# Folding most of a bitonic sort's sign inversions into the exchanges behind them, in a four-layer graph network

**Trace summary.** One profiled execution on the slowest core, in us unless ns is written; L12 is line 12 of the kernel. 1 busy time (PEld: TensorE's weight loads), 2 busy tenths in 40 slices (PEclk: granted clock), 3 DMA queues, 4 the chain that ended last, 5 costly groups with the idle time before them and its releaser, 6 DMA issues.

```text
span 3824.1 us, 61878 instructions
## 1 busy us (share of the span) xinstructions
PE 2790.9 (73%) x17675; PEld 2068.5 (54%) x17675; DVE 2206.9 (58%) x7969; ACT 2101.8 (55%) x4876; POOL 1645.2 (43%) x1679
## 2 busy tenths in 40 slices
PE   7467777787778876625565555565556799999998
PEld 7345566666566665624444444444445466666665
DVE  5558998889889887625555555555556322221111
ACT  3046888788888875305776767676768211111111
POOL 0356666666666554156665656665563000000000
PEclk9779999999999998757877877777788899999999
DMA  2755787878777776533333333333332455565553
GB/s 58 125 138 141 209 225 220 222 221 228 221 221 221 219 216 169 167 86 99 107 114 105 112 106 107 115 111 110 106 107 102 189 202 202 202 218 197 193 197 141
DMA packets 468736, 616.55 MB, mean 161 GB/s; under 512 B 66950, under 2 KB 364990, under 8 KB 455593
## 3 DMA queue, kind: packets, MB, share of 16 engines
q1 hardware_dynamic: 367599, 442.54, 36.6%
q0 software_dynamic: 53472, 109.46, 12.4%
q10 hardware_dynamic: 47322, 60.48, 4.5%
HBM read 411.17 MB, written 201.05 MB: 160 GB/s over the span
## 4 chain that ended last, share of the span: by engine, by line
PE 38%; DVE 25%; issue 12%; ACT 10%; another core or an unknown queue 9%; DVEq 2%; DMA 2%; ACTq 1%; SPq 1%; POOL 0%; POOLq 0%
PE bank L2641 20%; ACT arena L2077 4%; DVE acc L1099 3%; DVE acc L1350 3%; PE bank L2435 3%; ACT arena L2067 2%; DVE arena L1106 2%; PE bank L2732 2%; PE bank L2387 2%; PE bank L2379 2%; PE bank L2671 2%; PE bank L2694 2%; PE bank L2672 2%; DVE arena L736 2%
## 5 line engine op out<-in xcount | busy, mean ns | idle before, releaser
L2775 POOL DMA_INDIRECT arena<-gat_table,pick x816 | 823.3, 1009 | 546.4 <-PE bank L2368 311.8
L2775 POOL DMA_INDIRECT arena<-message_table,pick x816 | 788.7, 967 | 493.7 <-issue 215.8
L2077 ACT ACTIVATE arena<-arena 128x257 bf16<-128x257 f32 x1250 | 572.9, 514 | 1.6 <-DMA arena<-row_starts 1.6
L1350 DVE TENSOR_TENSOR acc<-acc,bank 128x128 f32 x816 | 232.4, 285 | 562.1 <-remote 320.6
L2067 ACT CAST arena<-bank 128x512 bf16<-128x512 f32 x625 | 362.1, 580 | 316.7 <-remote 251.7
L2694 PE MATMUL bank<-arena 128*128 128x128 f32 x1632 | 377.4, 339 | 38.7 <-DMA arena<-message_table,pick 19.0
L2641 PE MATMUL bank<-arena 128*128 128x384 bf16 x2401 | 402.7, 327 | 3.3 <-DVE arena L1442 3.3
L2641 PE MATMUL bank<-arena,acc 128*128 128x384 bf16 x2401 | 400.1, 326 | 0.0
L2671 PE MATMUL bank<-arena,local 128*128 128x256 bf16 x626 | 197.7, 330 | 275.2 <-ACT arena L2067 104.5
L2671 PE MATMUL bank<-arena,pick 128*128 128x256 bf16 x624 | 205.4, 342 | 262.9 <-ACT arena L2067 95.1
L1503 DVE TENSOR_REDUCE arena<-bank 128x128 f32<-128x384 f32 x98 | 50.2, 553 | 574.0 <-PE bank L2641 574.0
(11 more groups left out here) (396 smaller groups left out, 5694.7 us busy)
## 6 DMA issues: line engine op xcount, KB each, us to landing
adjacency<-arena SPq DMA_DIRECT2D x125, 640.0 KB
filter_table<-arena SPq DMA_DIRECT2D x196, 256.0 KB
arena<-filter_table SPq DMA_DIRECT2D x722, 64.0 KB
message_table<-arena ACTq DMA_DIRECT2D x157, 256.0 KB
arena<-adjacency SPq DMA_DIRECT2D x25, 1600.0 KB
acc<-adjacency SPq DMA_DIRECT2D x25, 1600.0 KB
arena<-adjacency SPq DMA_DIRECT2D x25, 1536.0 KB
acc<-adjacency SPq DMA_DIRECT2D x25, 1536.0 KB
```

The lines of the kernel that those rows point to most:

```text
L1350: e.tensor_tensor(a, a, banks[t % len(banks)][:, s * P:(s + 1) * P], ALU.add).then_inc(sums, 1)
L2077: ins = e.activation(pair_sign[j % PAIR_RING][:, k, :], row_start[w % ROWS_DEEP][:, :], ACT.Sign, scale=-1.0, bias=edge_at[:, q:q + 1])
L2775: e.indirect_dma_start(out=dst, out_offset=None, in_=table, in_offset=bass.IndirectOffsetOnAxis(ap=index, axis=0)).then_inc(done, 16)
```

**Old kernel.**

| | before |
|---|---|
| median of 3 runs | 3827.27 us (3823.57 to 3828.95) |
| the profiled execution, its span | 3825.97 us, 3824.1 us |
| busy, TensorE / VectorE / ScalarE / GpSimd | 73% / 58% / 55% / 43% |
| busy on VectorE in each 250 us from 250 to 1500 us | 218, 224, 223, 220, 222 us |
| first exchange of the sort, last exchange | 219.8 us, 1461.8 us |
| the first tail step at turn 217 (the degree table) | 1589.8 us |
| gathers of the second layer begin | 1648.7 us |

**Task.**

```python
edge_index = jnp.stack([src, dst])
x = _layernorm(x + gat(x, edge_index, W, att_src, att_dst, bias, ...))      # softmax over each dst, sum of h[src]
x = _layernorm(x + cfconv(x, edge_attr_128, edge_index, ...))               # msg = xn[dst] * f(edge); summed by src
x = _layernorm(x + gcn(x, edge_index, W, b))                                # h[src] * norm, summed by dst
x = _layernorm(x + gin(x, edge_index, W1, b1, W2, b2))                      # x[src], summed by dst
```

**Patch.** Of 17 flips, those of phases 1 and 10 stay. In phases 2 to 9 and 11 to 16 the first exchange is a "fold": four `scalar_tensor_tensor` operations on 128 x 256 keys each compute the min or the max of one key and -1 times the other. In phase 17 the first exchange ("last") does so in two operations. The flip of phase 10 now goes to the other tile. The sort is 30 background steps shorter on all engines, and the small sign table shrinks to one column.

```diff
     for k in range(1, LOGN + 1):
-        plan.append(("flip", k))
+        if k in (1, LOGF):
+            plan.append(("flip", k))
...
+            first = d == distances[0] and k not in (1, LOGF)
+            plan.append(("pair" if not first else "fold" if k < LOGN else "last", abs(d)))
...
-                        if k < LOGF:
-                            four = max(4, 2 << k)
-                            first = 2 if k == 1 else four // 4
-                            some = f.rearrange("p (n q) -> p n q", q=four)[:, :, first:first + four // 2]
+                        if k == 1:
+                            some = f.rearrange("p (n q) -> p n q", q=4)[:, :, 2:4]
                             e.tensor_scalar(some, some, -1.0, None, ALU.mult).then_inc(step, 1)
-                        elif k == LOGF:
-                            low, high = f[:, 0:SF // 2], f[:, SF // 2:SF]
-                            e.tensor_scalar(low, low, sign_col[:, 0:1], None, ALU.mult)
-                            e.tensor_scalar(high, high, sign_col[:, 0:1], -1.0, ALU.mult, ALU.mult).then_inc(step, 1)
                         else:
-                            e.tensor_scalar(keys[1 - cur][:, :].bitcast(F32), f, sign_col[:, k - LOGF:k - LOGF + 1], None,
-                                            ALU.mult).then_inc(step, 1)
+                            g = keys[1 - cur][:, :].bitcast(F32)
+                            half = SF // 2
+                            e.tensor_scalar(g[:, 0:half], f[:, 0:half], sign_col[:, 0:1], None, ALU.mult)
+                            e.tensor_scalar(g[:, half:SF], f[:, half:SF], sign_col[:, 0:1], -1.0, ALU.mult, ALU.mult
+                                            ).then_inc(step, 1)
                             cur = 1 - cur
...
-                        e.tensor_tensor(b[:, :, 0, :], a[:, :, 0, :], a[:, :, 1, :], ALU.min)
-                        e.tensor_tensor(b[:, :, 1, :], a[:, :, 0, :], a[:, :, 1, :], ALU.max).then_inc(step, 1)
+                        if kind == "pair":
+                            e.tensor_tensor(b[:, :, 0, :], a[:, :, 0, :], a[:, :, 1, :], ALU.min)
+                            e.tensor_tensor(b[:, :, 1, :], a[:, :, 0, :], a[:, :, 1, :], ALU.max).then_inc(step, 1)
+                        elif kind == "last":
+                            e.scalar_tensor_tensor(b[:, :, 0, :], a[:, :, 1, :], -1.0, a[:, :, 0, :], ALU.mult, ALU.min)
+                            e.scalar_tensor_tensor(b[:, :, 1, :], a[:, :, 1, :], -1.0, a[:, :, 0, :], ALU.mult, ALU.max
+                                                   ).then_inc(step, 1)
+                        else:
+                            of, to = (keys[j][:, :].bitcast(F32).rearrange("p (n q m) -> p n q m", q=4, m=k)
+                                      for j in (cur, 1 - cur))
+                            for plus, minus, low, high in ((0, 1, 0, 1), (3, 2, 2, 3)):
+                                e.scalar_tensor_tensor(to[:, :, low, :], of[:, :, minus, :], -1.0, of[:, :, plus, :],
+                                                       ALU.mult, ALU.min)
+                                ins = e.scalar_tensor_tensor(to[:, :, high, :], of[:, :, minus, :], -1.0, of[:, :, plus, :],
+                                                             ALU.mult, ALU.max)
+                            ins.then_inc(step, 1)
```

More of the change, by code:

```diff
@@ L127, in sort_plan @@
                 over = d < 0
-            plan.append(("pair", abs(d)))
+            first = d == distances[0] and k not in (1, LOGF)
+            plan.append(("pair" if not first else "fold" if k < LOGN else "last", abs(d)))
     return plan
@@ L338, in build_program @@
         sign_and_scratch = part([P, SF], U32)
-        sign_bits = sign_and_scratch[:, SW:SW + LOGN + 1 - LOGF]
-        sign_places = sign_and_scratch[:, SW + LOGN + 1 - LOGF:SW + LOGN + 2 - LOGF]
+        sign_bits = sign_and_scratch[:, SW:SW + 1]
         sign_col = sign_bits.bitcast(F32)
@@ L1631, in vector @@
             own(e.tensor_scalar(pad_row[:, :], iota_part[:, :], float(NB * P), None, ALU.add))
[L1632 to L1638, removed]
+            t = own(e.tensor_scalar(sign_bits, place[:, 0:1], 31 - LOGF, SIGN, ALU.logical_shift_left, ALU.bitwise_and))
             after(t)
@@ L1775, in sort_keys @@
                     if kind == "flip":
-                        if k <= LOGF:
+                        if k == 1:
                             cur = 1 - cur
@@ L2793, in second_list @@
                     for kind, _ in PLAN:
-                        for _ in range({"flip": 2, "turn": TURN_TURNS, "pair": 1}[kind]):
+                        for _ in range({"flip": 2, "turn": TURN_TURNS}.get(kind, 1)):
                             yield
```

**Effect.** The kernel needs nearly the same time, 0.42% more.

| | median | runs | ratio to before, 95% interval |
|---|---|---|---|
| before | 3827.38 us (3817.70 to 3834.68) | 10 | |
| after | 3841.79 us (3836.93 to 3852.67) | 10 | 1.0042 [1.0030, 1.0055] |
| after, measured again on chip 9 | 3839.04 us (before: 3829.17 us) | 12 (29) | 1.0021 [1.0008, 1.0034] |

The kernel became slower by some 10 to 14 us. Its profiled execution took 3841.33 us (span 3839.5 us). The record numbers the chips of the later runs (9, 10 and 3) but not that of the first measurement, so the two ratios may come from two chips or from one.

What follows compares the result with a forecast made beforehand. While the sort runs, VectorE was taken to bound the loop, busy 220 of 250 us. The terms -1 + 5 - 22 + 4 = -14 us gave 3813 us, 8 in 10 between 3793 and 3831 us.

Steps and rivals of the forecast that it cites:

- the strongest one against the forecast: Table's small transfers and key store among full turns cost over 20 us, denser turns 15 us: 3842 us; slower: 0.15.
- The work: VectorE's direct work in the sort: 8.8 us of flips go, folds and last exchange add about 7.8 us; 1 us less.
- The gain at the end of the loop: Step table's 16 us of VectorE work and some 6 us of waits leave the loop's last turns: -22 us.
- this rearrangement costs some 5 us: Sort ends near turn 172 instead of 197: denser turns before, turns without sort behind, VectorE limiting only the former; +5 us.
- The free turns: Turns behind the sort: 5.3 us each instead of 6.2, from 5.0 us of TensorE and ScalarE work in each.
- about 4 us of it to be paid again: Step table moved into turns that no longer carry exchanges: about 4 us of the gain paid again there.
- The estimate of 480 ns: Each of a fold's four operations on 256 elements, put between the rows for 128 (349 ns) and 512 (744 ns).

**Why the prediction was wrong.**

The forecast was 3813 us, faster by 14 us, with a range of 3793 to 3831 us and a chance of 0.15 for slower; the kernel measured 3841.79 us, slower by 14 us. The way it ended, at 3842 us, had been named as the strongest one against the forecast, with over 20 us for the table among full turns and 15 us for the denser turns; on chip 9 the turns up to tick 168 became 17.2 us longer and the ones with the table 17.3 us.

**The work was read rightly.** The forecast said that the folded operations would save VectorE 1 us in all. Its busy time fell by 2.4 us; a fold operation took 436 ns where 480 ns were estimated. With two empty steps put back ahead of each phase that had lost its flip, so that only the operations differed from the kernel before, the ratio was 1.0008 [0.9993, 1.0022].

**The gain at the end of the loop was there.** The first loop is counted in ticks, one a turn, of the attention layer; the forecast put 22 us on taking the step table (which rows the second layer gathers) out of its last turns. From tick 185 on, the loop became 26 us shorter, 25 us of it VectorE's work that had gone elsewhere.

**The first failed step: "this rearrangement costs some 5 us".** It assumed that turns packed more densely with exchanges would cost about what the turns behind the sort, free of exchanges, would give back. They cost more and gave back less. On one chip, ticks 40 to 168 went from 840.8 to 857.7 us: 7.4 us more work of VectorE, and 9.5 us more idle time that the forecast had no term for. The free turns were to take 5.3 us each instead of 6.2. But the 128 ticks before the change took 6.57 us each, and in a folded kernel on chip 10 whose table was kept in its old turns, so that 17 ticks had neither exchanges nor table, these took 6.19 us each, with VectorE idle for a fifth of the time, ScalarE busy for 85% and the transfers at 0.83 of their engines and 228 GB/s. A free turn gave back some 0.4 us and not 0.9. The limit there is not VectorE; which it is, the busy shares do not tell. The estimate had gone by the busy times of TensorE and ScalarE alone.

**The second failed step: "about 4 us of it to be paid again".** Ticks 168 to 185, into which the table moved, had the same work of VectorE (97.5 and 97.2 us) and took 130.9 us instead of 113.7 us, 17 us more, all idle. At 1368 us the table's 4-byte writes went onto the queue that feeds every turn; for 8 us the core's transfers moved 10 GB/s or less, a filter store issued behind the writes was on the chain of waits for 16.3 us, and VectorE stood for 5.0 and 8.2 us. At the end of the loop, where the writes were before, there were no filter stores. But the stall is not what decided between slower and faster: a folded kernel with 14 of the empty steps put back has it too, with waits of VectorE of 3.1 and 11.0 us, and was no slower than the kernel before. With the table back in its old turns, on chip 10, the loop from tick 168 on took 269 us against 271 us on chip 9, since the freed turns idled instead.

**The main cause** is the removal of the empty steps ahead of the seven phases that begin with a turn of the key tile by TensorE, and not the fold. A flip had stood there for two steps. Putting these 14 of the 30 steps back brought the folded kernel from 3839.0 to 3822.9 us on the same chip, 0.9988 [0.9974, 1.0002] times the kernel before; in the traces, ticks 40 to 168 had 13.5 us less work of VectorE and 10.4 us less idle time. The other 16 steps, of the short phases, were a gain: with all 30 put back the kernel took 3833.4 us. The place of the steps counts and not their number: on chip 10, 30 empty steps gave the folded kernel 3873.9 us behind the sort, 3882.0 us ahead of it and 3888.0 us with two behind each fold, where the kernel before took 3872.4 us. Behind the sort they bring back nearly the whole loss without any slack ahead of the turns, so that slack is one way to remove the loss and not the only one. And the kernel before, its flips unfolded but without steps of their own, took 1.0071 [1.0044, 1.0097] times as long as with them, though there TensorE waits for the flips as well.

**What stays open.** How the 14 steps save the time was not shown. They keep the exchanges thin in turns in which VectorE is 89% busy and the transfers are at 0.80, and they stand between an exchange and TensorE's turn of the tile. Thin exchanges alone are not enough: with two empty steps behind each fold the exchanges were as thin as before, and the kernel was the slowest folded one of its chip. TensorE's waits for an exchange at its transposes are not enough either: over its two queues they were 7.6 and 10.2 us before the change, 17.9 and 16.6 us after it, 37 us in that slowest kernel and none in the fastest; but with the same 14 steps behind the turns instead of ahead, on chip 3, they were 1.8 us and the ratio was 1.0014 [1.0000, 1.0029]. That this last kernel is slower than the one with the steps ahead is not clear of the difference between chips. How much of the first measured loss belongs to the table's place is open too: with the table late the ratio was 1.0009 [0.9993, 1.0024] on chip 10, where the kernel after did not run, and the loss itself was 14 us in one group of runs and 10 us in another.

**What to carry to other kernels.**

In a loop where several engines follow one order, an empty step of a background task is not always waste. Here the same 30 empty steps were worth 14 us more or less by their place alone, some of them were best removed and others best kept, and only runs told which. Before removing one, look at which engine reads the result in the next step. Work that is packed closer costs its full time and more where the engine is at its limit, and what it frees elsewhere is worth only the distance to the next limit, which the busy times of two engines did not give. A task with small writes should be looked at by what else is on its queue in the turns to which it moves.

**What the runs showed of the hardware that was not expected.**

- `scalar_tensor_tensor` on 128 x 512 fp32 in SBUF took 689 ns, about as long as `tensor_tensor` (686 ns), and 436 ns on 128 x 256; with one operand in PSUM it took 745 ns. The estimate of 480 ns, which leaned on the latter, had been 10% too high.
- Behind one write of the step table, 4 bytes an element, all transfers of the core fell to 10 GB/s or less for 8 us, and four filter loads on the same queue took 9.36 us to issue instead of some 2 us (4.23 us in the trace of the first measurement). In the kernel before it was at most 37 GB/s from 1520.5 to 1528 us, with little waiting for it.
- The same kernel before measured 3829.2, 3862.5 and 3872.4 us on chips 9, 3 and 10, and 3827.4 us at first: a spread of 1.2%, three times the effect under study. The ratio of after to before came out as 1.0042 [1.0030, 1.0055] and 1.0021 [1.0008, 1.0034] in two groups of runs.
